# Splitting the first loads over two DMA queues and reordering the start of a graph-network kernel

## The diff under test

Of the first graph's four feature tiles, three are now loaded through ScalarE's DMA queue and one stays on SyncE's. GpSimd waits for the b3 rows ahead of the low part of the second graph's x, where it waited behind it. The high part of W3 is made on VectorE, where ScalarE made it, and VectorE makes both parts of it ahead of the low part of the first graph's second support (`s2`), where its part came behind. TensorE waits for W3's low part once, ahead of the loop, where it waited in each step.

```diff
-            for k, loaded in enumerate(x_tile_loaded + x_loaded[:1]):
+            for k in range(MT):
                 cols = slice(k * P, (k + 1) * P)
                 sp.dma_start(adj_raw[0][:, :, cols], first_adj[:, :, cols]).then_inc(block_loaded[k], DMA)
-                sp.dma_start(x_rows[0][:, k], x_dram[0, :, k]).then_inc(loaded, DMA)
+                if k == 0:
+                    sp.dma_start(x_rows[0][:, 0], x_dram[0, :, 0]).then_inc(x_tile_loaded[0], DMA)
...
+            pool.wait_ge(b3_loaded, DMA)
             lo_of_x(0, 1)
-            pool.wait_ge(b3_loaded, DMA)
...
             def support3(r, u, groups):
 
-                pe.wait_ge(w_lo_ready, 3)
...
             support2(0, 0)
+            pe.wait_ge(w_lo_ready, 3)
...
+            for t, loaded in enumerate(x_tile_loaded[1:] + x_loaded[:1]):
+                act.dma_start(x_rows[0][:, t + 1], x_dram[0, :, t + 1]).then_inc(loaded, DMA)
             for k in range(MT):
                 hi_of_turn(0, 0, k)
-            def hi_of_w(n):
-                act.wait_ge(w_loaded[n], DMA)
-                if n == 2:
-                    act.wait_ge(w_hi_ready, 2)
-                nc.scalar.activation(w_hi[:, n], w_raw[:, n], ACT.Copy).then_inc(w_hi_ready, 1)
-
-            hi_of_w(0)
+            act.wait_ge(w_loaded[0], DMA)
+            nc.scalar.activation(w_hi[:, 0], w_raw[:, 0], ACT.Copy).then_inc(w_hi_ready, 1)
...
             s2(0)
-            hi_of_w(2)
...
             def lo_of_w(n):
-                if n == 1:
+                if n > 0:
                     dve.wait_ge(w_loaded[n], DMA)
                     nc.vector.tensor_copy(w_hi[:, n], w_raw[:, n]).then_inc(w_hi_ready, 1)
...
+            lo_of_w(2)
             s2(0)
-            lo_of_w(2)
```

## The computation

```python
def _gcn_layer(x, adj, W, b):
    support = jnp.einsum('bnf,fh->bnh', x, W)
    return jnp.einsum('bnm,bmh->bnh', adj, support) + b
h = jax.nn.relu(_gcn_layer(x, adj, W1, b1))
h = jax.nn.relu(_gcn_layer(h, adj, W2, b2))
out = _gcn_layer(h, adj, W3, b3)
return _layernorm(x + out, axis=-1)
# x: (16, 512, 256) f32, adj: (16, 512, 512) f32, W1..W3: (256, 256), b1..b3: (256,)
```

## Baseline

| What | Before |
|---|---|
| Time, median of 3 | 417.9 us |
| Time of the profiled execution | 417.9 us |
| Span of the profiled execution | 416.1 us |
| Granted TensorE clock, mean | 0.997 of full speed |
| PE busy | 408.5 us (98%), 2536 matmuls |
| DVE busy | 308.6 us (74%) |
| ACT busy | 177.9 us (43%) |
| POOL busy | 102.1 us (25%) |
| TensorE's share of the chain that ended last | 95% |
| DMA, all engines | 35.06 MB, mean 84 GB/s |

### Profiler output for the unedited kernel

One profiled execution on the slowest core, in us unless ns is written; L12 is line 12 of the kernel. 1 busy time (PEld: TensorE's weight loads), 2 busy tenths in 40 slices (PEclk: granted clock), 3 DMA queues, 4 the chain that ended last, 5 costly groups with the idle time before them and its releaser, 6 DMA issues.

```text
span 416.1 us, 6974 instructions
## 1 busy us (share of the span) xinstructions
PE 408.5 (98%) x2536; PEld 366.3 (88%) x2536; DVE 308.6 (74%) x649; ACT 177.9 (43%) x301; POOL 102.1 (25%) x77
## 2 busy tenths in 40 slices
PE   8999999999999999999999999999999999999994
PEld 5789989898898989989898898989989898898984
DVE  3754977959687795977959687795977959687545
ACT  2645163352625416163352625426163352624343
POOL 3222202323122232202323122232202323125012
PEclk9999999999999999999999999999999999999998
DMA  7993062260804417062260804417062260201003
GB/s 240 208 179 57 16 145 43 83 119 25 165 11 125 76 50 151 15 147 39 81 120 25 175 2 124 77 50 151 22 135 46 96 108 25 76 2 50 2 2 102
DMA packets 137341, 35.06 MB, mean 84 GB/s; under 512 B 117104, under 2 KB 136816, under 8 KB 137328
## 3 DMA queue, kind: packets, MB, share of 16 engines
q1 hardware_dynamic: 137184, 34.74, 38.0%
q10 hardware_dynamic: 144, 0.13, 0.1%
HBM read 26.48 MB, written 8.39 MB: 84 GB/s over the span
## 4 chain that ended last, share of the span: by engine, by line
PE 95%; DVE 2%; DMA 1%; ACT 1%; issue 0%; SPq 0%; POOL 0%; DVEq 0%; ACTq 0%
PE acc_b L319 11%; PE acc_b L321 11%; PE acc_b L320 11%; PE acc_c L319 10%; PE acc_c L321 10%; PE acc_c L320 10%; PE acc_a L351 5%; PE acc_a L352 5%; PE acc_a L355 5%; PE acc_a L319 5%; PE acc_a L321 5%; PE acc_a L320 5%; DMA adj_raw<-in_adj 1%; DVE stats L698 0%; DVE y L696 0%; ACT acc_c L523 0%
## 5 line engine op out<-in xcount | busy, mean ns | idle before, releaser
L262 POOL TENSOR_TENSOR x_lo<-x_rows,x_hi 128x1024 fp32r<-128x1024 f32 x15 | 36.1, 2409 | 157.6 <-DVE x_hi L658 157.6
L319 PE MATMUL acc_c<-s_hi,adjT_hi 128*128 128x256 f32 x248 | 69.6, 281 | 0.3 <-DVE s_lo L631 0.3
L321 PE MATMUL acc_c<-s_hi,adjT_lo 128*128 128x256 f32 x248 | 69.2, 279 | 0.0
L320 PE MATMUL acc_c<-s_lo,adjT_hi 128*128 128x256 f32 x248 | 69.2, 279 | 0.0
L517 ACT ACTIVATE axT_hi<-acc_a 128x512 fp32r<-128x512 f32 x32 | 19.2, 599 | 104.6 <-PE acc_a L321 103.2
L510 ACT ACTIVATE adjT_hi<-turned 128x512 fp32r<-128x512 f32 x62 | 36.7, 599 | 55.2 <-DVE turned L614 51.0
L277 POOL TENSOR_TENSOR rstd<-var_eps,minus_half 128x2 f32<-128x2 f32 x30 | 22.2, 741 | 140.0 <-DVE var_eps L686 140.0
L712 DVE TENSOR_SCALAR y<-y,mean,rstd 128x256 f32<-128x256 f32 x56 | 50.3, 939 | 4.1 <-POOL rstd L277 3.3
L319 PE MATMUL acc_b<-adjT_hi,s_hi 128*128 128x512 f32 x128 | 49.8, 389 | 0.0
L321 PE MATMUL acc_b<-adjT_hi,s_lo 128*128 128x512 f32 x128 | 49.8, 389 | 0.0
L320 PE MATMUL acc_b<-adjT_lo,s_hi 128*128 128x512 f32 x128 | 49.8, 389 | 0.0
(11 more groups left out here) (90 smaller groups left out, 974.6 us busy)
## 6 DMA issues: line engine op xcount, KB each, us to landing
adj_raw<-in_adj SPq DMA_DIRECT2D x60, 256.0 KB, 4.4
out_y<-y SPq DMA_DIRECT2D x31, 256.0 KB, 2.2
x_rows<-in_x SPq DMA_DIRECT2D x15, 512.0 KB, 3.5
adj_raw<-in_adj SPq DMA_DIRECT2D x1, 1024.0 KB, 7.8
w_raw<-in_W SPq DMA_DIRECT2D x3, 256.0 KB, 4.7
x_rows<-in_x SPq DMA_DIRECT2D x4, 128.0 KB, 3.9
b_rows<-in_b SPq DMA_DIRECT2D x1, 512.0 KB, 11.6
out_y<-y ACTq DMA_DIRECT2D x1, 128.0 KB, 2.5
```

What stands on the lines that cost most here:

```text
L262: nc.gpsimd.tensor_tensor(x_lo[:], x_rows[s][:], x_hi[:].bitcast(F32), ALU.subtract).then_inc(x_lo_ready, 1)
L319: nc.tensor.matmul(acc, st_hi, mv_hi, start=start, stop=False)
L320: nc.tensor.matmul(acc, st_hi, mv_lo, start=False, stop=False)
L321: return nc.tensor.matmul(acc, st_lo, mv_hi, start=False, stop=stop)
```

## Expected

The prediction took TensorE to bound the kernel (busy 408.5 of 416.1 us). From 417.9 us it added 1.0 us for x_lo behind the b3 wait and took off 0.1, giving 418.8 us, range 418.0 to 419.6 us.

## Timing with the edit

Run time went up by 1.2%.

The changed kernel takes 423.12 us (median of 4, 421.98 to 423.56) against 417.98 us before (median of 4), a ratio of 1.0118 (95% interval 1.0096 to 1.0140): slower by 5.1 us, where 418.8 us (418.0 to 419.6) was forecast. The profiled execution took 423.22 us, its span 421.4 us, 5.3 us over that of before.

A forecast was written before the change was run, and what follows sets the result against it.

The forecast's parts named there:

- Moving TensorE's one wait out of the loop is worth nothing visible.: TensorE's wait for W3's low part, moved ahead of the loop: the forecast gave it no visible effect on the time.
- VectorE's idle time of 1.51 us covers W3's cast of 0.42 us and subtraction of 0.68 us: On VectorE ahead of s2's low part: the W3 split moved from ScalarE (0.63 us) fits into idle time there.
- the sum: The forecast's total for the whole kernel: 417.9 + 1.0 - 0.1 = 418.8 us.
- The 1.0 us for the b3 wait ahead of x_lo: GpSimd, second graph: b3 lands at 20.4 us, x_lo is ready at 22.8, TensorE idles from 21.8: plus 1.0 us.
- 0.6 us earlier was assumed: Landing of the b3 rows at the start: 20.4 us in place of 20.99, from DMA capacity free between 2 and 4 us.
- 0.1 us: Taken off in the forecast's total for the kernel, between 417.9 + 1.0 and 418.8 us.
- the row at 21.80 us: Timeline of the kernel before: read as TensorE taking up the second graph's x_lo at 21.80 us without a wait.
- the split loads would matter by some tenths at most: Start: second adjacency block may land some tenths later beside ScalarE's queue; loads behind gain at most about 0.6 us.

## Review

### Why the prediction was wrong

**The main cause.** The change costs 5.1 us (417.98 to 423.12 us) because TensorE's wait for W3's low part was moved from the third support to the place ahead of the loop, where an aggregation follows that has no use for W3, while W3's low part became ready only at 25.15 us. TensorE stood idle for 3.44 us, and ran the matmuls behind the stop at half its clock until past 28 us, which cost 1.54 us more. With that one wait put back in the changed kernel it took 418.84 us; with the wait alone moved in the kernel before, 422.21 us. In the changed kernel W3's low part was late because two GpSimd operations lay over the VectorE operations that make it; with the wait left where the change has it and no GpSimd operation there, the kernel took 418.68 us.

**"Moving TensorE's one wait out of the loop is worth nothing visible."** This is the step that failed: it put the moved wait at nothing, as if the wait were only an instruction to be saved. A wait hoisted out of a loop is also an earlier wait: in the kernel before, W3's low part was ready at 24.29 us, and TensorE wanted to begin the aggregation at 21.91 us, so the trace of the kernel before showed a stop of 2.4 us for the old order on VectorE. The first matmul that uses it came at 35.66 us, in the third support. The new order on VectorE makes it earlier: with the split undisturbed there, it was ready at 21.76 us and the aggregation began 0.3 us later than before. The prediction compared none of these times.

**The claim that VectorE's idle time of 1.51 us covers W3's cast of 0.42 us and subtraction of 0.68 us** failed too. The durations were those of an undisturbed VectorE; in the changed kernel they were 1.48 and 2.71 us, because x_lo and the addition of b3 ran on GpSimd from 19.72 to 24.61 us. With x_lo put ahead of the b3 wait again and the addition of b3 held back until the split of W3 was done, they took 0.42 and 0.69 us and the kernel 418.68 us. With GpSimd's order alone put back, the cast took 2.10 us under the addition and the free subtraction 0.69 us, for 420.26 us. So the two halves work together: the moved wait makes TensorE depend on the split, and the overlap makes the split 3.1 us longer (4.19 against 1.10 us).

The Trainium skill says on the page "SBUF — State Buffer", section "Who interferes with whom", that GpSimd's SBUF ports are VectorE's second pair, and that a VectorE instruction with two inputs in SBUF contends with a GpSimd instruction that reads SBUF. By the same section a cast can run in a mode that uses both pairs, and then, of it and a GpSimd instruction, the one that issues second "fully blocks". The traces agree in the main: the cast ended 0.29 us after GpSimd's 2.39 us addition and W3's subtraction 0.54 us after its 2.52 us one, and two subtractions with one input in PSUM took their usual 1.28 us together under GpSimd's x_lo.

**The clock was no term of the sum**, since the sum had no long stop. After the stop the granted clock was 0.50 (1.2 GHz) from 26 to 28 us, and the aggregation took 7.01 us in place of 5.47, which is 1.54 of the 5.3 us of span. With 15 matmuls on zeros put into the wait the clock stayed at 1.00 and the aggregation took 5.57 us. That kernel still took 422.94 us: its profiled execution lost 1.0 us elsewhere, at 327 us, for a reason that stays open. So the clock's share is shown in the stage and not in the total. The Trainium skill says on the page "TensorE: Matmul & The Clock Gate", section "What's actually happening", that the lower level is the default and that activity lifts it; the trace agrees in that the clock fell behind the stop and rose again under steady matmuls.

**The 1.0 us for the b3 wait ahead of x_lo.** The mechanism exists, but it is smaller and not what set the end. The b3 rows came at 19.72 us in place of 20.99 (0.6 us earlier was assumed), x_lo was ready at 22.12 us, and TensorE was still waiting for W3. Not all of these 1.27 us need be the change's doing: two other kernels with the feature tiles on SyncE as before (TensorE's wait alone moved, and the change with TensorE's wait and the loads put back) have the b3 rows at 20.45 and 20.01 us. With TensorE's wait and the loads put back the term shows in the trace: TensorE waits for x_lo, which is 0.44 us of the 0.64 us by which the aggregation begins later, and the kernel takes 419.05 us against 418.04. How much of that 1.0 us is this term stays open, as no run put back GpSimd's order together with TensorE's wait. The forecast also took off 0.1 us, for which its working names no source. And the row at 21.80 us in which it reads TensorE taking up x_lo is the weight load for the x_hi matmul in front; the sum is the same.

**That the split loads would matter by some tenths at most** held for the time. The second adjacency block came 0.83 us later (TensorE's transposes of it at 6.52 us in place of 5.69), which is more than some tenths, but by 18.56 us TensorE was only 0.10 us behind the kernel before. With TensorE's wait put back, the kernel stood at 1.0025 times the one before with the split loads and at 1.0028 without them; the intervals overlap and leave room for some 0.7 us either way.

### What to carry to other kernels

A wait taken out of a loop stands earlier in its engine's program: before doing so, look up in the trace when its semaphore is reached and when the engine gets to the new place, since everything behind the wait stops for it, needed or not. A VectorE cast from SBUF to SBUF, or a subtraction with both inputs in SBUF, kept its usual duration here only where GpSimd wasn't working on SBUF; where it was, the operation ended 0.3 to 0.5 us behind GpSimd's, and that is how to count it. And a stop of TensorE may have to be counted with what follows it at the lower clock, here 1.5 us on top of 3.4 us.

### What the runs showed of the hardware that was not expected

- VectorE behind GpSimd: a cast of 128x512 from SBUF took 0.42 us alone and 1.40 to 2.10 us under GpSimd, and a subtraction with both inputs in SBUF 0.68 and 2.71 to 2.77 us. GpSimd's own operations went from 2.40 to at most 2.58 us. The casts ended 0.3 us behind GpSimd's operation and the subtractions 0.5 us, a little less than their own undisturbed times. VectorE's subtractions with one input in PSUM kept their duration under it (1.28 us for two).
- The clock after a short stop: after 2.68 us without a matmul the granted clock was still 1.00 for the first 0.8 us of work and then fell, and the aggregation took 7.17 us. After 2.04 us it fell 0.5 us into the work that followed, and this aggregation took 7.17 us too. By the mean granted clock that happened in two runs of five of that kernel, which took 1.3 to 2.1 us more than the other three.
- With the wait ahead of the loop, 0.46 to 0.47 us passed from the end of W3's low part to the first matmul behind it, in all five kernels that have it there (25.15 to 25.61 us in the changed kernel, 23.67 to 24.13 us with the wait alone moved). With the wait put back, 0.15 us passed from the end of x_lo, whose wait stands inside the loop, to the same matmul (22.46 to 22.61 us). What the difference comes from wasn't tested.
